# Merging the last block with the layer before it, and folding its norm into the expert weights

**Trace summary.** One profiled execution on the slowest core, in us unless ns is written; L12 is line 12 of the kernel. 1 busy time (PEld: TensorE's weight loads), 2 busy tenths in 40 slices (PEclk: granted clock), 3 DMA queues, 4 the chain that ended last, 5 costly groups with the idle time before them and its releaser, 6 DMA issues. The chain is left out here.

```text
span 253.9 us, 9015 instructions; the slowest of 8 cores (248.4 to 253.9 us)
## 1 busy us (share of the span) xinstructions
PE 218.4 (86%) x3173; PEld 162.4 (64%) x3173; DVE 187.7 (74%) x998; ACT 170.8 (67%) x512; POOL 144.3 (57%) x204
## 2 busy tenths in 40 slices
PE   0379999878989999969999988968999689989893
PEld 0376778447677868757878676656788548845341
DVE  0649898174568899947998785799999624856994
ACT  2045777679887897956989954977895535163563
POOL 5333688756768897975799892635434200031453
PEclk9999999999999999988999999999999979999998
DMA  5994684534223222610000000000000000000002
GB/s 177 325 316 144 158 229 119 144 104 113 65 75 89 82 85 83 145 15 4 3 6 4 4 3 0 3 0 1 4 0 4 0 0 0 3 0 1 0 0 83
DMA packets 18961, 16.43 MB, mean 65 GB/s; under 512 B 2965, under 2 KB 17254, under 8 KB 18918
## 3 DMA queue, kind: packets, MB, share of 16 engines
q1 hardware_dynamic: 18784, 15.86, 22.3%
q10 hardware_dynamic: 134, 0.02, 0.0%
HBM read 11.66 MB, written 4.20 MB: 62 GB/s over the span
## 5 line engine op out<-in xcount | busy, mean ns | idle before, releaser
L1068 ACT ACTIVATE E<-S,smin 128x140 f32<-128x140 f32 x128 | 51.0, 404 | 2.0 <-DVE smin L1003 2.0
L955 POOL TENSOR_TENSOR FR<-E,erec 128x280 f32<-128x280 f32 x64 | 41.3, 655 | 18.0 <-DVE erec L1012 16.6
L171 POOL TENSOR_TENSOR rs<-ve,halfneg 128x4 f32<-128x4 f32 x32 | 32.9, 1028 | 27.8 <-DVE ve L163 26.9
L1134 PE MATMUL PP<-keep,FR 128*112 128x128 f32 (+2 forms) x256 | 37.9, 278 | 3.3 <-ACT PT L992 1.8
L992 ACT ACTIVATE PT<-PP 112x512 f32<-112x512 f32 x48 | 28.4, 591 | 15.8 <-PE PP L1134 15.4
L1003 DVE CUSTOM_DVE_ANT_0 S<-SP,tab 128x140 f32<-128x140 f32 x128 | 29.8, 297 | 9.6 <-PE SP L1121 9.5
L1134 PEld LDWEIGHTS PP<-keep,FR 128*112 128x112 f32 (+2 forms) x256 | 27.9, 128 | 13.6 <-issue 7.5
L1068 ACT ACTIVATION_READ_ACCUMULATOR E<-S,smin 128x1 f32 x128 | 24.8, 194 | 0.0
L1121 PE MATMUL SP<-KEY,Q 32*32 32x140 f32 x1024 | 19.1, 290 | 3.6 <-issue 1.7
L1149 PE MATMUL OP<-PT,V 112*32 112x64 f32 x1024 | 18.3, 223 | 2.9 <-issue 2.9
L1149 PEld LDWEIGHTS OP<-PT,V 112*32 112x32 f32 x1024 | 15.5, 111 | 6.0 <-issue 5.8
(11 more groups left out here) (320 smaller groups left out, 574.6 us busy)
## 6 DMA issues: line engine op xcount, KB each, us to landing
V<-values SPq DMA_DIRECT2D x72, 56.0 KB
att<-in_x SPq DMA_DIRECT2D x4, 512.0 KB, 8.4
xT<-in_xt SPq DMA_DIRECT2D x4, 512.0 KB, 12.5
values<-vtok SPq DMA_DIRECT2D x9, 224.0 KB, 3.9
tab<-bias_table SPq DMA_DIRECT2D x8, 210.0 KB
bias_table<-far SPq DMA_DIRECT2D x3, 210.0 KB
EW<-in_expw SPq DMA_DIRECT2D x1, 512.0 KB
out<-oT SPq DMA_DIRECT2D x4, 128.0 KB, 1.7
```

Source lines behind the costliest of these rows:

```text
L171: inc(nc.gpsimd.tensor_tensor(rs[k][:, m, :], ve[k][:, m % 2, :], halfneg[:], ALU.pow), f"rs{k}")
L955: nc.gpsimd.tensor_tensor(frames[:, g % DEEP], E[:, g % DEEP], erec[:, g % DEEP, :].unsqueeze(2).broadcast_to([P, 2, NK]), ALU.mult).then_ ...
L1068: nc.scalar.activation(E[:, g % DEEP, t, :], S[:, g % DEEP, t, :], ACT.Exp, bias=smin[:, g % DEEP, t:t + 1], scale=-1.0, accum_out=esum[:, ...
L1134: ins = nc.tensor.transpose(PP[g % 2][0:keys_in, at:at + P], FR[:, g % DEEP, begin:begin + keys_in], ident)
```

**Old kernel.**

| | before |
|---|---|
| median of 3 runs | 255.11 us (254.75 to 257.6) |
| profiled execution | 255.66 us |
| span of its slowest core (core 1) | 253.9 us |
| spans of all cores | 248.4 to 253.9 us |
| granted TensorE clock, mean by core | 0.975 to 0.996 |
| PE busy, share of the span | 218.4 us (86%) |
| DVE busy | 187.7 us (74%) |
| ACT busy | 170.8 us (67%) |
| POOL busy | 144.3 us (57%) |

**Computes.**

```python
t = _to_tokens(x)
t = t + _L1_attn_ref(_ln_t(t), L1_attn_W, L1_attn_b)
t = t + _L1_ffn_ref(_ln_t(t), L1_ffn_router_w, L1_ffn_router_b, L1_ffn_expert_w, L1_ffn_expert_b)
...
def _L1_attn_ref(x, W, b):     # causal linear attention
    q, k, v = ...              # from x @ W.T + b
    q = jax.nn.elu(q) + 1.0
    k = jax.nn.elu(k) + 1.0
    kv_cum = jnp.cumsum(jnp.einsum('bti,btj->btij', k, v), axis=1)
    k_cum = jnp.cumsum(k, axis=1)
    num = jnp.einsum('bti,btij->btj', q, kv_cum)
    den = jnp.einsum('bti,bti->bt', q, k_cum)[..., None] + 1e-06
    return num / den

def _L1_ffn_ref(x, router_w, router_b, expert_w, expert_b):   # 8 experts, the best 2
    router_probs = jax.nn.softmax(x @ router_w + router_b, axis=-1)
    top_p, top_i = jax.lax.top_k(router_probs, K)
    top_p = top_p / jnp.sum(top_p, axis=-1, keepdims=True)
    expert_out = jnp.einsum('bnd,edc->bnec', x, expert_w) + expert_b
    gathered = jnp.take_along_axis(expert_out, top_i[..., None], axis=2)
    return jnp.einsum('bnk,bnkc->bnc', top_p, gathered)
```

**Modification.**

- The two blocks become one. The last periods of the layer are written out and interleaved with the work on the core's own bands: the first of them starts when the seventh band's tokens are there, the second after the eighth. GpSimd copies most of the own bands' inputs (`own_t0`, `own_features`). PSUM banks of the layer are reused.
- The last norm is folded. `td` is not made: the expert weights and the router's are multiplied by the centering matrix in the layer's periods (`CENTRED`), `t1` itself is transposed, and the norm's factor `rs6` is multiplied onto the logits and onto the gates (`scaled_gate`).
- VectorE finishes attention and statistics of both bands before the first `gating`. The second band's choice is no longer interleaved step by step with the experts' additions, but goes in two pieces.
- `base` is gone: the expert biases are added by TensorE while the output is transposed (`output`). Six of the eight `osum` additions go from VectorE to GpSimd.
- The dummy matmuls (`warm`) of this part are gone. The query's feature map uses one Exp, and VectorE (band 0) or an Identity of ScalarE (band 1) in place of the Relu.

First the order of VectorE that is taken out, then the core of what comes in:

```diff
-                own_values(0)
-                own_values(1)
-                first_state()
-                for w in range(OWN):
-                    features(w)
-                for u in range(1, U):
-                    running(u)
-                    if u == 1:
-                        mask(0)
-                    if u == T:
-                        mask(1)
-                attended(0)
-                stats(0)
-                attended(1)
-                stats(1)
-                offset6(1)
-                dve.wait_ge(late_set, RANK_SET)
-                for n in range(STEPS + 1):
-                    gating(0, n)
-                step = AHEAD
-                for n in range(AHEAD):
-                    gating(1, n)
-                def based(w):
-                    dve.wait_ge(eb_made, w + 1)
-                    tt(base[:, w, :], t1[:, w, :], G[0][:], ALU.add).then_inc(base_ready, 1)
-                    dve.wait_ge(base_ready, w + 1)
-                    dve.wait_ge(gated, w + 1)
-                based(0)
-                for u in range(T):
-                    for e in range(4):
-                        expert(u, e)
-                        if e == 2 and u:
-                            total(u - 1)
-                        if step <= STEPS:
-                            gating(1, step)
-                            step += 1
-                total(T - 1)
-                based(1)
-                for e in range(4):
-                    for u in BY_TURNS:
-                        expert(u, e)
-                for u in range(T + 2, U):
-                    for e in range(4):
-                        expert(u, e)
-                        if e == 1 and u == T + 2:
-                            total(T)
-                        if e == 2:
-                            total(u - 1)
-                total(U - 1)
...
+                band_of_pool = pool.value_load(own_band[0:1, 0:1], min_val=0, max_val=NBLK - OWN)
...
-            PERIODS = range(1, NBLK + 2)
+            PERIODS = range(1, NBLK)
...
+            G, M, N, SUM_OWN = (P_Z1, XN, Z3, TN), (U_T, SUM), Z2, KEYS
...
+            CENTRED = ((EW[:, 0:BLK], BLK), (EW[:, BLK:], BLK), (RW[:], NE))
...
+                def own_t0(w):
+                    done(pool, "t0_ready", LAST - 1 + w)
+                    nc.gpsimd.tensor_copy(my_t0[:, w:w + 1, :], t0[:, bass.ds(band_of_pool + w, 1), :]).then_inc(my_t0_ready, 1)
+                def own_features(w):
+                    done(pool, "kf_ready", LAST - 1 + w)
+                    nc.gpsimd.tensor_copy(my_kf[:, w:w + 1, :], kf[:, bass.ds(band_of_pool + w, 1), :]).then_inc(my_kf_ready, 1)
+                own_t0(0)
+                rstd(pool, 5, LAST)
+                own_features(0)
+                own_t0(1)
+                done(pool, "tnT_ready", LAST)
+                nc.gpsimd.tensor_copy(my_tnT[:, 1:2, :], tnT[:, bass.ds(band_of_pool + 1, 1), :]).then_inc(my_tnT_ready, 1)
+                own_features(1)
+                tt = nc.gpsimd.tensor_tensor
+                for w in range(OWN):
+                    pool.wait_ge(ve6_ready, w + 1)
+                    tt(rs6[:, w, :], ve6[:, w, :], halfneg[:], ALU.pow).then_inc(rs6_ready, 1)
+                def total(u):
+                    w, t = divmod(u, T)
+                    pool.wait_ge(sums, 2 * u + 2)
+                    pool.wait_ge(chain, linked(u, 3))
+                    tt(osum[:, w, tile(t)], acc[:, w, tile(t)], part_sum[:, w, tile(t)], ALU.add).then_inc(osum_ready, 1)
+                for u in range(U):
+                    w, t = divmod(u, T)
+                    pool.wait_ge(prods, 4 * u + 4)
+                    wait(pool, sums, 2 * (u - 1))
+                    tt(half[:, u % 2], prod[:, u % 2, 0:2, :], prod[:, u % 2, 2:4, :], ALU.add).then_inc(sums, 1)
+                    pool.wait_ge(sums, 2 * u + 1)
+                    tt(part_sum[:, w, tile(t)], half[:, u % 2, 0, :], half[:, u % 2, 1, :], ALU.add).then_inc(sums, 1)
+                    if 1 <= u < U - 1:
+                        total(u - 1)
...
+                    if 2 <= k < 2 + len(CENTRED):
+                        act.wait_ge(centre_made, k - 1)
+                        to, width = CENTRED[k - 2]
+                        copy(to, P_Z1[:, 0:width]).then_inc(centred, 1)
...
+                def query_exp(w):
+                    act.wait_ge(q_made4, w + 1)
+                    nc.scalar.activation(eq[:, w, :], G[w][:], ACT.Exp, bias=vec[:, VI["lbq"]:VI["lbq"] + 1]).then_inc(q_read, 1)
+                def own_keys(w):
+                    act.wait_ge(k_turned, w + 1)
+                    copy(kfT[:, w, :], G[OWN + w][:]).then_inc(kfT_ready, 1)
+                turned_tokens(LAST - 1)
+                done(act, "tnT_ready", LAST - 1)
+                copy(my_tnT[:, 0, :], tnT[:, bass.ds(band_of_act, 1), :].rearrange("p w n -> p (w n)")).then_inc(my_tnT_ready, 1)
...
+                key_exp(LAST - 1)
+                query_exp(0)
+                norm_back(LAST, 2)
+                turned_tokens(LAST)
+                own_keys(0)
+                act.wait_ge(m_steps, 1)
+                copy(chosenT[:], MT).then_inc(mT_ready, 1)
+                key_exp(LAST)
+                query_exp(1)
+                act.wait_ge(feature_steps, 1)
+                nc.scalar.activation(em[:, 1, :], G[1][:], ACT.Identity, bias=lbq1[:]).then_inc(q_read, 1)
+                own_keys(1)
...
+                turned_t1(0)
+                gate_exp(0)
+                products(0)
+                products(1)
+                turned_t1(1)
+                gates(0)
+                products(2)
+                products(3)
+                gate_exp(1)
+                output(0)
+                gates(1)
+                products(4)
+                products(5)
+                output(1)
+                products(6)
+                products(7)
+                output(2)
+                output(3)
...
+                def features(w):
+                    if w == 1:
+                        dve.wait_ge(q_read, 3)
+                        stt(qf[:, w, :], eq[:, w, :], 1.0, em[:, w, :], ALU.min, ALU.max).then_inc(qf_ready, 1)
+                        return
+                    dve.wait_ge(q_read, 1)
+                    nc.vector.tensor_scalar(em[:, w, :], eq[:, w, :], 1.0, None, ALU.min).then_inc(feature_steps, 1)
+                    dve.wait_ge(feature_steps, 2)
+                    stt(qf[:, w, :], G[w][:], lbq1[:], em[:, w, :], ALU.add, ALU.max).then_inc(qf_ready, 1)
...
+                def attended(w):
+                    for n in range(2):
+                        pair = slice(2 * n, 2 * n + 2)
+                        dve.wait_ge(num_made, T * w + 2 * n + 2)
+                        nc.vector.tensor_scalar_add(
+                            den[:, w, pair],
+                            attn_bank(w, 2 * n)[0][:, 0:2 * (P + 1)].rearrange("p (t n) -> p t n", t=2)[:, :, P],
+                            1e-6).then_inc(den_steps, 1)
+                        dve.wait_ge(den_steps, 4 * w + 2 * n + 1)
+                        nc.vector.reciprocal(rden[:, w, pair], den[:, w, pair]).then_inc(den_steps, 1)
+                        dve.wait_ge(den_steps, 4 * w + 2 * n + 2)
+                        dve.wait_ge(my_t0_ready, w + 1)
...
+                    if n == 0:
+                        dve.wait_ge(logits_made, w + 1)
+                        dve.wait_ge(rs6_ready, w + 1)
+                        ins = tt(scaled_lg[:, w], G[1][:, w * T * NE:(w + 1) * T * NE].rearrange("p (t e) -> p t e", t=T),
+                                 wide(rs6), ALU.mult)
+                    elif n <= 12:
+                        dve.wait_ge(gate_steps, STEPS * w + n)
...
+                        ins = tt(below[:, w], lg[:, w], wide(top1), ALU.subtract)
+                    elif n == 4:
+                        ins = stt(w1_[:, w], below[:, w], 0.0, rank[:], ALU.is_equal, ALU.mult)
...
+                    elif n == 17:
+                        dve.wait_ge(gate_steps, STEPS * w + 16)
+                        ins = tt(g1_rs[:, w, :], g1[:, w, :], rs6[:, w, :], ALU.mult)
+                    elif n == STEPS:
+                        dve.wait_ge(gate_steps, STEPS * w + 18)
+                        tt(scaled_gate[:, w], both[:, w], wide(g1_rs), ALU.mult).then_inc(gated, 1)
+                        return
...
+                def expert(u, e):
+                    w, t = divmod(u, T)
+                    if e == 0:
+                        dve.wait_ge(moe_made, made(u, 1))
+                    else:
+                        dve.wait_ge(chain, linked(u, e - 1))
+                    stt(acc[:, w, tile(t)], expert_banks(u)[1][:, tile(e)], scaled_gate[:, w, t, 4 + e:5 + e],
+                        (acc if e else t1)[:, w, tile(t)], ALU.mult, ALU.add).then_inc(chain, 1)
...
+                layer_end(dve, Z3, LAST)
+                stats(dve, 5, LAST, t0[:, LAST], "t0_ready")
+                key_features(LAST - 1)
+                layer_normed(LAST, 2)
```

(167 more changed lines are left out.)

509 lines of the change are left out of this document (199 added, 310 removed).

**Outcome.** The edit cost 1.9% of the run time.

The changed kernel took 259.49 us (median of 4 runs); the kernel before, run beside it, 254.93 us. The ratio is 1.0189, with a 95% interval of 1.0134 to 1.0244: slower by 1.9%, about 4.8 us, where 246 us was forecast. Executions in which a die ran at a lowered clock (the longest took 272.39 us) are left out of the ratio, which leaves two of the changed kernel and makes it differ slightly from the quotient of the two medians.

The account below looks back on a forecast made before the run. From 198 us on, VectorE's list and its dependencies were taken to bound the kernel. The terms 8.5 + 1.8 - 0.3 gave 10 us less, 1 us was taken back: about 9 us less, 246 us, between 242 and 251.5.

Parts of the forecast that it names:

- The idle time at the border of the two blocks: Between last band's keys and first choice: band 0's attention fills VectorE's waits, removing 8.5 of 9.5 us idle.
- From the first choice to the last sum: Choices, experts and sums at the kernel's end: VectorE's list sums to 21 us, where it took 22.8 us.
- the 4.1 us between the first gate and the first expert: Before the experts: two base additions of 0.68 us and the wait for them, which the change removes.
- The end, from the last sum: Transposes, copy and store after the last sum: stays at 3.1 us, plus 0.3 us for the bias matmuls.
- 1 us was taken back: Allowance against the gain: GpSimd's added copies and sums may slow VectorE, and centering adds matmuls to three full periods.
- The way to the other side: During the choices: without dummies PE falls to half clock, experts' matmuls set the end, 258 us; slower got 0.04.

**Why the prediction was wrong.**

**The main cause.** The change made the kernel 1.9% slower (259.49 us against 254.93) because TensorE runs out of work while VectorE makes the first choice of experts, and then computes the next matmuls at half clock. It runs out of work by the order of its list: the next matmul needs a bank that is free only after the first choice, and the second band's transpose and logits stand behind it. The kernel before had dummy matmuls in this part, which the change removed. On the slowest core TensorE was idle for 4.08 us, the granted clock then was 0.58 and 0.50 in two stretches of 5 us, and a pair of passes over 512 columns took 2.08 us where it takes 1.02 at full clock. With four dummy matmuls put back in this one gap, and nothing else changed, the clock stayed at 1.00 and the ratio to the kernel before went from 1.0189 to 0.9967 (254.65 us against 256.09): 2.2%, about 5.6 us, which is all that was lost. In the profiles, the time from the first choice to the last sum fell from 28.1 to 26.1 us in the median core, and from 30.3 to 26.1 us on the slowest; the two kernels were not run side by side, and where the rest of the 5.6 us lies is not shown. The 26.1 us at full clock are still 3.3 more than the kernel before took there and 5 more than was forecast: that part is the order itself. With TensorE's list put in a better order and one copy of ScalarE moved with it, and without dummies, the ratio was 0.9895: this shortens both the gap and VectorE's wait. The other way round, the kernel before without its dummy matmuls took 260.9 us against 256.09, a ratio of 1.0256.

The Trainium skill ("TensorE: Matmul & The Clock Gate", Part 1: The HAM clock gate) says that the array's default is the lower clock, and that activity releases it. The traces agree: on the slowest cores of these two profiles the lower level followed a stretch in which TensorE had little to do (2.58 of 5 us busy here, 2.97 and 2.10 in the kernel before without dummies), the clock was back at 0.89 after a stretch in which TensorE was busy for all 5.00 us, and useless matmuls held the upper level as well as useful ones.

Point by point:

- **The idle time at the border of the two blocks would be filled: 8.5 us.** Right in kind, 2 us too large. From the last band's addition to the first step of the choice it took 29.9 us before and 23.4 after, medians of 8 cores: 6.5 us. What holds the other 2 us was not tested.
- **From the first choice to the last sum VectorE's list would bound: 21 us instead of 22.8.** This step failed. It took 28.1 us in the median core, and 30.9 in the worst. VectorE's own work was sized about right: with TensorE's and ScalarE's lists in a better order and dummies in the gaps the stage took 21.5 us. But on the slowest core of the changed kernel VectorE waited 5.11 us for the second band's logits, and 4.59 us for a sum of GpSimd. Half clock is only part of it: with the clock held by dummies the two waits were still 2.27 and 3.99 us. The first was in the trace before, as 1.22 us. The prediction put the 4.1 us between the first gate and the first expert down to the base additions and their wait; in fact they held this wait, eight steps of the second choice and one base addition. I summed one engine's list and did not walk through TensorE's, which was in the diff: a matmul that needs the first choice's products stands ahead of the second band's transpose and logits, and an output that waits for GpSimd stands ahead of the last unit's experts. With the first of the two put right, the choices came 5.9 us apart instead of 9.8, and the kernel took 253.05 us against 256.09 (0.9895). With both it took 250.43 us against 256.78 (0.9758). Each move also changed how the clock went, so these gains are of order and clock together.
- **The end, from the last sum, would grow by 0.3 us.** It grew by 1.9 us, from 3.15 to 5.0. Each output tile is now two f32 matmuls of two passes each, 0.49 and 0.48 us at full clock, in place of one transpose. So the last output, two tiles, takes 0.44 us of TensorE in the kernel before (core 1, the first line) and 2.3 us in the changed one (core 2, the start of the first and the end of the last matmul), where the clock falls again on the way; on core 6, at full clock, it is 1.7 us. On cores 1 and 4 it also waited for the output before it, at half clock, and there the end took 6.2 us.

```profile
250.87 0.44 PE L1826 MATMUL G<-keep,osum 128*128 128x128 f32 x2 [0.92 <-DVE osum L1682]
...
252.20 0.49 PE L1914 MATMUL XN<-keep,osum 128*128 128x128 f32 x2 [0.36 <-DVE osum L1743]
...
253.69 0.79 PE L1915 MATMUL XN<-gateT,EBX 32*128 32x128 f32 x2
```

- **1 us was taken back for GpSimd's copies and for the centering matmuls.** The centering left no trace in the time: VectorE starts the last band's last addition at 193.4 to 194.2 us in the mean of the 8 cores in four kernels with the same code up to there, at 194.4 in the kernel before, and at 195.6 in the profile of the changed kernel. Whether GpSimd slows VectorE was not measured apart.
- **The way to the other side was named, and priced too low.** I wrote that TensorE falls to half clock without the dummies, with 258 us, and gave "slower" 4 in 100. The rows before the change spoke for more. In the layer's tail the clock stood at 0.72 in one stretch on the slowest core and at 0.55 to 0.75 on five of the other seven, in a part where TensorE had waited; right behind the numerators, where it would have waited again, 3.6 us of dummies stood in the timeline (below) and the clock was 1.00. Their removal was in the diff. The rival was a term of the sum, to be added unless something else fills the gap. Its figure, 258 us, came close to the 259.49 us measured, but not in every step: it named half clock and GpSimd's list, not the wait for the second band's logits.

```profile
221.66 3.62 PE L192 MATMUL G<-keep 128*128 128x512 f32 x8
```

Both moves together with four dummies ahead of the last outputs (249.02 us against 256.78, ratio 0.9697) come close to the 3.6% that were forecast for the change as it was. So the gain that I saw in VectorE's idle time was there, and order and clock took it back.

The cores differ by how their clock went. Where it held at 1.00 through the experts, choice to last sum took 26.1 us; where it stood at 0.50 for ten microseconds, 30.9. Before, all cores agreed to 0.1 us. Since the slowest core sets the time, the kernel loses more than the median core does. The medians of the stages add up to a loss of 0.6 us. The slowest core's span grew by 3.2 us in the two profiles, of which 0.6 is a later start of the whole tail, and the tail itself makes -6.8, +7.5 and +1.9 us. The rest of the 4.8 us measured lies between executions, and no profile settles it.

**What to carry to other kernels.**

A dummy matmul in a tuned kernel marks a gap of TensorE: before it is removed, find what fills the gap in the new order, and count the matmuls behind it at half clock if nothing does. When a stage's time is summed from one engine's list, walk through the lists of the others too, and look for an instruction that waits for a late result while the next stage's inputs stand behind it. Moving two such instructions was worth more here than four dummies in the gap: ratios to the kernel before of 0.9895 and then 0.9758, against 0.9967.

**What the runs showed of the hardware.**

In the kernel with only the second band's transpose and logits moved ahead (253.05 us), four of the eight cores (0, 1, 6 and 7) showed a granted clock of 0.81 from 205 us on for about 30 us, with lower stretches in between on two of them, while the other four stayed at 1.00 up to 220 us. Core 0, windows from 205 us and from 220 us:

```profile
205.00:210.00 5.00, 5.00 (x36) 4.54 (x35) 3.85 (x14) 1.86 (x3) 0.45 (x1) 0.81 0.00 0
...
220.00:225.00 5.00, 5.00 (x20) 2.81 (x18) 4.29 (x24) 2.05 (x8) 0.63 (x2) 0.81 0.00 2
```

TensorE is busy all the time in both, so this isn't the fall after idle time. It is a steady value between the two levels. From the last band to the first choice the two cores that stayed at it (6 and 7) took 24.8 us, 1.4 more than the 23.4 us of the cores at 1.00; the two with lower stretches in between (0, down to 0.65, and 1, down to 0.62) took 25.8 and 25.9 us. The Trainium skill, on the same page as above ("TensorE: Matmul & The Clock Gate", Seeing it yourself), tells of a limiter that takes a whole die to 13/16 of the clock, which is 0.81, once three of its cores run dense matmuls. The value agrees. That the whole die falls does not agree here: two cores of either die had it.
